# The first feed-forward product in fp32r, from high and low parts packed to rows of 128

**Profile.** How to read it: one execution, slowest core, us unless ns; L and a number is a source line. 1 busy time by engine, 2 the same in 40 slices (tenths; PEclk the granted TensorE clock), 3 DMA queues, 4 the chain that set the end, 5 groups by cost and what they waited for, 6 DMA issues and landing times. The chain is left out here.

```text
span 2879.4 us, 47965 instructions
## 1 busy us (share of the span) xinstructions
PE 2677.8 (93%) x12860; PEld 1499.6 (52%) x12860; DVE 1963.1 (68%) x2885; ACT 1902.2 (66%) x3324; POOL 472.4 (16%) x1164
## 2 busy tenths in 40 slices
PE   6999899998999988999889998899998999999978
PEld 3454465544655446554565545655455554565536
DVE  5786587855777467784767846787477884777725
ACT  3577656775567755777557775577755777557755
POOL 0122101321012310222102220023200223002220
PEclk8999999999999999999999999999999999999989
DMA  3000210012100121001210011100211002010001
GB/s 96 23 26 23 76 40 28 26 30 68 48 27 20 30 74 44 26 25 38 59 45 25 26 50 52 46 21 25 72 35 41 26 18 83 27 42 23 22 6 44
DMA packets 140936, 112.06 MB, mean 39 GB/s; under 512 B 9546, under 2 KB 135466, under 8 KB 140810
## 3 DMA queue, kind: packets, MB, share of 16 engines
q1 hardware_dynamic: 140810, 110.35, 13.3%
HBM read 51.60 MB, written 25.17 MB: 27 GB/s over the span
## 5 line engine op out<-in xcount | busy, mean ns | idle before, releaser
L551 DVE TENSOR_REDUCE MP<-PS 128x1 f32<-128x1024 f32 (+1 forms) x1024 | 1222.3, 1219 | 421.4 <-PE PS L833 419.0
L450 ACT ACTIVATE PE_<-PS 128x512 f32<-128x512 f32 x2048 | 1104.8, 594 | 409.2 <-PE PS L916 400.0
L916 PE MATMUL PS<-QA,KA 128*128 (+1 forms) x2048 | 732.4, 438 | 20.6 <-ACT PE_ L450 13.5
L833 PE MATMUL PS<-KA,QC 128*128 128x512 f32 (+1 forms) x2048 | 664.7, 431 | 19.0 <-issue 14.7
L916 PEld LDWEIGHTS PS<-QA,KA 128*128 128x128 f32 x2048 | 349.1, 190 | 553.1 <-ACT PE_ L450 464.1
L888 PE MATMUL PS<-PE_,V 128*32 128x512 f32 x4096 | 550.2, 609 | 0.1
L833 PEld LDWEIGHTS PS<-KA,QC 128*128 128x128 f32 x2048 | 378.2, 193 | 131.7 <-issue 45.3
L1014 PE MATMUL PS<-XNT,W 96*128 (+1 forms) x768 | 364.9, 628 | 19.9 <-issue 19.9
L325 POOL TENSOR_TENSOR TMP<-ST 128x4 f32<-128x4 f32 x192 | 35.9, 203 | 1922.4 <-DVE ST L582 1922.4
L1043 PE MATMUL PS<-W,T 128*128 128x192 f32 x1536 | 284.0, 339 | 39.3 <-DVE X L720 26.9
L1043 PEld LDWEIGHTS PS<-W,T 128*128 128x128 f32 x1536 | 265.4, 198 | 63.1 <-ACT T L487 56.1
(11 more groups left out here) (81 smaller groups left out, 1772.9 us busy)
## 6 DMA issues: line engine op xcount, KB each, us to landing
XL<-in_x SPq DMA_DIRECT2D x64, 384.0 KB, 3.7
XR<-in_x SPq DMA_DIRECT2D x64, 384.0 KB, 3.3
out_x<-X SPq DMA_DIRECT2D x64, 384.0 KB, 2.6
QC<-QA SPq DMA_DIRECT2D x208, 64.0 KB, 1.9
QA<-QA SPq DMA_DIRECT2D x64, 128.0 KB, 2.3
KA<-KA SPq DMA_DIRECT2D x64, 128.0 KB, 2.4
QC<-QA SPq DMA_DIRECT2D x8, 384.0 KB, 3.0
W<-in_fc SPq DMA_DIRECT2D x2, 288.0 KB
```

Source lines behind the costliest of these rows:

```text
L450: nc.scalar.activation(PE_[:, t % PS_SLOTS, :], PS[:, score_bank(j, t), :], ACT.Exp).then_inc(exp_done, 1)
L551: nc.vector.tensor_reduce(where, PS[:, bank:bank + 2, :], AX.XY, ALU.max).then_inc(max_done, 1)
L833: ins = nc.tensor.matmul(PS[:, bank + h, :], QC[:, slot * P:(slot + 1) * P], keys, start=True, stop=True)
L916: nc.tensor.matmul(PS[:, score_bank(j, t), :], KA[:, t * P:(t + 1) * P], QA[:, bass.ds(j * CH, CH)], start=True, stop=True).then_inc(s2_do ...
```

**Starting point.**

| | before |
|---|---|
| time, median of three runs | 2887.43 us (2882.75 to 2889.41) |
| span of the profiled execution | 2879.4 us |
| TensorE matmul busy | 2677.8 us (93%) |
| TensorE weight loads busy | 1499.6 us (52%) |
| VectorE busy | 1963.1 us (68%) |
| ScalarE busy | 1902.2 us (66%) |
| GpSimd busy | 472.4 us (16%) |
| attention, 480 to 520 us: TensorE, VectorE, ScalarE busy | 40.00, 31.28, 30.83 us |
| feed-forward, 720 to 740 us: TensorE, VectorE, ScalarE busy | 19.81, 16.19, 13.44 us |

**Reference program.**

```python
# layer 0
q, k, v = x @ w_q, x @ w_k, x @ w_v                  # 24 columns each
x = gamma * (softmax(q @ k.T) @ v) @ w_o + x
# layer 1, sequence s = the normalised tokens in the direction that was picked
xn = (x - mu) / sqrt(var + eps) * norm_w + norm_b
h = s @ fc1_w.T + fc1_b                              # 192 -> 384
h = conv1d(h, conv_w, 3 taps, one channel each) + conv_b
out = x + (gelu(h) @ fc2_w.T + fc2_b)                # 384 -> 192
# directions: 0 row by row, 1 and 2 column by column, 3 columns from the last to the first
```

**Patch.** The scaled weights are split into a high part `WH` in fp32r and the rest, `WL`. The normalised tokens are split likewise when they leave PSUM: ScalarE writes the high part in fp32r, and VectorE subtracts it from the same bank and writes the low part (`low_xnt`). The 192 channels now lie as 128 and 64 rows: part 0 holds the high parts of channels 0 to 127, part 1 the high and the low parts of channels 128 to 191 in one tile of 128 rows, part 2 the low parts of channels 0 to 127. Each block of the hidden layer is the sum of six fp32r products (three parts by `WH` and `WL`) where it was two fp32 products. In attention the normalisations and the copies move a few steps ahead, and what waited for the copy waits for the low part.

```diff
+NORM_AFTER = (18, 19, 21, 22)
+XNT_AFTER = (25, 31)
...
-        XNT = sb("XNT", [HC, 2, L])
+        XNT = sb("XNT", [P, 3, L], F32R)
...
+        for tile, given in ((NWC, nwc), (NBC, nbc), (W1, fc1)):
...
+            loads += [part(0, 0, HC, 0, 0), part(HC, 0, P - HC, 1, 0),
+                      part(0, 1, C - P, 1, P - HC), part(C - P, 1, C - P, 1, P - HC)]
...
+        def xnt_part(k, c):
+
+            return by_column(XNT[0:part_rows(k), k, :])[:, :, bass.ds(c * RW, RW)]
+
+        def xnt_low_part(k, c):
+
+            tile = XNT[:, 2, :] if k == 0 else XNT[C - P:P, 1, :]
+            return by_column(tile)[:, :, bass.ds(c * RW, RW)]
...
-                        if t in (19, 21, 23, 25):
-                            normalise(b, j - 1, (t - 19) // 2)
-                        if t in (27, 31):
-                            copy_xnt(b, j - 1, 0 if t == 27 else 1)
+                        if t in NORM_AFTER:
+                            normalise(b, j - 1, NORM_AFTER.index(t))
+                        if t in XNT_AFTER:
+                            copy_xnt(b, j - 1, XNT_AFTER.index(t))
...
+            nc.vector.tensor_copy(WH[:, :, :], W1[:, :, :]).then_inc(w1_high, 1)
+            dve.wait_ge(w1_high, 1)
+            nc.vector.tensor_tensor(WL[:, :, :], W1[:, :, :], WH[:, :, :].bitcast(F32), ALU.subtract).then_inc(setup, 2)
...
+            def low_xnt(b, c, k):
+
+                dve.wait_ge(xnt_a, b * (2 * NCH) + c * 2 + (k + 1))
+                carry(dve)
+                nc.vector.tensor_tensor(xnt_low_part(k, c), turned(k), xnt_part(k, c).bitcast(F32),
+                                        ALU.subtract).then_inc(xnt_low, 1)
...
+                    if with_out and (u == min(13, units - 1) or units == 0):
+                        low_xnt(b, j - 1, 0)
                     if with_out and (u == min(14, units - 1) or units == 0):
                         sum_weighted(b, j - 1)
+                    if with_out and u == max(units - 1, 0):
+                        low_xnt(b, j - 1, 1)
...
-                            if with_out and q == 7:
-                                transpose_xn(b, j - 1, 1)
+                            if with_out and q in (6, 7):
+                                transpose_xn(b, j - 1, q - 6)
...
-                    if with_out and q == 6:
-                        transpose_xn(b, j - 1, 0)
...
-                            for k in range(2):
-                                ins = nc.tensor.matmul(place(m), W1[:, k, m * P:(m + 1) * P], view(k),
-                                                       start=(k == 0), stop=(k == 1))
+                            for k, part in enumerate((0, 1, 0)):
+                                for weights in (WH, WL):
+                                    ins = nc.tensor.matmul(place(m), weights[:, part, m * P:(m + 1) * P], view(k),
+                                                           start=(k == 0 and weights is WH), stop=(k == 2 and weights is WL))
                             ins.then_inc(fc1_done, 1)
```

More of the change, by code:

```diff
@@ L57, in conv_seq_two_layers @@
         NWB = sb("NWB", [P, C])
-        NWC = sb("NWC", [HC, 2])
-        NBC = sb("NBC", [HC, 2])
+        NWC = sb("NWC", [P, 2])
+        NBC = sb("NBC", [P, 2])
         NB0 = sb("NB0", [P, C])
-        W1 = sb("W1", [HC, 2, DIN])
+        W1 = sb("W1", [P, 2, DIN])
+        WH = sb("WH", [P, 2, DIN], F32R)
+        WL = sb("WL", [P, 2, DIN], F32R)
         FB1 = sb("FB1", [P, M1])
@@ L157, in conv_seq_two_layers @@
         xnt_a = sem("xnt_a")
+        xnt_low = sem("xnt_low")
+        w1_scaled = sem("w1_scaled")
+        w1_high = sem("w1_high")
         g_ready = sem("g_ready")
@@ L183, in conv_seq_two_layers @@
             (WQKV[:, :, :], wqkv), (WO[:, :], wo), (gam[:, :], gamma), (NWB[:, :], nwb), (NB0[:, :], nb0),
-            (NWC[:, :], nwc), (NBC[:, :], nbc), (W1[:, :, :], fc1), (FB1[:, :], fc1b), (CW[:, :, :], cw),
+            (FB1[:, :], fc1b), (CW[:, :, :], cw),
             (CB[:, :], cb), (W2[:, :, :], fc2), (B2[:, :], fc2b), (SW1[:, :, :], sw1), (SB1[:, :], sb1),
@@ L187, in conv_seq_two_layers, with part @@
         ]
+        for tile, given in ((NWC, nwc), (NBC, nbc), (W1, fc1)):
+            def part(at, k, count, of, start):
+                if len(tile.shape) == 3:
+                    return tile[at:at + count, k, :], given[start:start + count, of, :]
+                return tile[at:at + count, k:k + 1], given[start:start + count, of:of + 1]
+            loads += [part(0, 0, HC, 0, 0), part(HC, 0, P - HC, 1, 0),
+                      part(0, 1, C - P, 1, P - HC), part(C - P, 1, C - P, 1, P - HC)]
         NW = len(loads)
@@ L204, in ahead_bank, with part_rows, by_column, turned @@
             return (0, 2, 0, 6, 0, 6)[k] if isinstance(quarter, int) and quarter == 0 else 0
+        def part_rows(k):
+            return (P, C - P)[k]
+        def by_column(tile):
+            return tile.rearrange("p (w h) -> p w h", h=HH)
+        def xnt_part(k, c):
[3 more added lines that the diff above has]
+            return by_column(tile)[:, :, bass.ds(c * RW, RW)]
+        def turned(k):
+            return PS[0:part_rows(k), 7, :].rearrange("p (h w) -> p w h", w=WW)
         def carry(engine):
@@ L218, in _ @@
             for dst, src in loads:
-                sp.dma_start(dst, src).then_inc(wload, 16)
+                sp.dma_start(dst, src, allow_slow_non_contiguous=True).then_inc(wload, 16)
             def load_x(n, c):
@@ L400, in copy_xnt @@
                 act.wait_ge(xnt_done, b * (2 * NCH) + c * 2 + (k + 3))
-                nc.scalar.activation(XNT[:, k, :].rearrange("p (w h) -> p w h", h=HH)[:, :, bass.ds(c * RW, RW)],
-                                     PS[0:HC, 7, :].rearrange("p (h w) -> p w h", w=WW), ACT.Copy).then_inc(xnt_a, 1)
+                nc.scalar.activation(xnt_part(k, c), turned(k), ACT.Copy).then_inc(xnt_a, 1)
             def normalise(b, j, t):
@@ L520, in _ @@
             for k in range(2):
-                nc.vector.tensor_scalar(W1[:, k, :], W1[:, k, :], NWC[:, k:k + 1], None, ALU.mult).then_inc(setup, 1)
+                nc.vector.tensor_scalar(W1[:, k, :], W1[:, k, :], NWC[:, k:k + 1], None, ALU.mult).then_inc(w1_scaled, 1)
+            dve.wait_ge(w1_scaled, 2)
+            nc.vector.tensor_copy(WH[:, :, :], W1[:, :, :]).then_inc(w1_high, 1)
+            dve.wait_ge(w1_high, 1)
+            nc.vector.tensor_tensor(WL[:, :, :], W1[:, :, :], WH[:, :, :].bitcast(F32), ALU.subtract).then_inc(setup, 2)
             dve.sem_inc(setup, 1)
@@ L687, in turn @@
                             gradient_input(b)
+                            low_xnt(b, NCH - 1, 0)
                         if c == 5:
                             gradient_sums(b)
+                if b is not None:
+                    low_xnt(b, NCH - 1, 1)
                 if n is not None:
@@ L778, in _ @@
                 for k in range(2):
-                    ins = nc.tensor.matmul(PS[:, 0, m:m + 1], W1[:, k, m * P:(m + 1) * P], NBC[:, k:k + 1],
-                                           start=(k == 0), stop=(k == 1))
+                    ins = nc.tensor.matmul(PS[:, 0, m:m + 1], W1[0:part_rows(k), k, m * P:(m + 1) * P],
+                                           NBC[0:part_rows(k), k:k + 1], start=(k == 0), stop=(k == 1))
             ins.then_inc(wb1, 1)
@@ L851, in output_projection @@
                     pe.wait_ge(pvs_ready, b * NCH + j + 2)
-                    pe.wait_ge(xnt_a, b * (2 * NCH) + j * 2)
+                    pe.wait_ge(xnt_low, b * (2 * NCH) + j * 2)
                 pe.wait_ge(x1_ready, b * (2 * NCH) + j * 2 + (h + 2))
@@ L871, in transpose_xn @@
                 else:
-                    pe.wait_ge(xnt_a, b * (2 * NCH) + j * 2 + 1)
+                    pe.wait_ge(xnt_low, b * (2 * NCH) + j * 2 + 1)
+                    carry(pe)
                 for t in range(TC):
-                    ins = nc.tensor.transpose(PS[0:HC, 7, t * P:(t + 1) * P], XN[:, t, k * HC:(k + 1) * HC], ident[:, :])
+                    ins = nc.tensor.transpose(PS[0:part_rows(k), 7, t * P:(t + 1) * P],
+                                              XN[:, t, k * P:k * P + part_rows(k)], ident[:, :])
                 ins.then_inc(xnt_done, 1)
@@ L967, in turn @@
                             pe.wait_ge(g_ready, b + 1)
-                            pe.wait_ge(xnt_a, b * (2 * NCH) + 2 * NCH - 1)
+                            pe.wait_ge(xnt_low, b * (2 * NCH) + 2 * NCH - 1)
                             nc.tensor.matmul(PS[:, 7, 0:NT], wdiff[:, :], GG[:, :], start=True, stop=True)
@@ L991, in feed_forward @@
                     pe.wait_ge(v_ready, n * NCH + (NCH + 1))
-                pe.wait_ge(xnt_a, b * (2 * NCH) + 2 * NCH)
+                pe.wait_ge(xnt_low, b * (2 * NCH) + 2 * NCH)
                 pe.wait_ge(dir_ready, b * 2 + 2)
```

**Outcome.** The edit hardly moved the run time (+0.36%).

| | before | after |
|---|---|---|
| time, median of six runs | 2884.71 us (2878.34 to 2889.41) | 2894.08 us (2888.46 to 2900.66) |
| span of the profiled execution | 2879.4 us | 2889.0 us |

The ratio of after to before is 1.0036, with a 95% interval of 1.0022 to 1.0049. The change makes the kernel slower by about 10 us, and the two profiled spans differ by 9.6 us as well, so the traces can be compared stage by stage.

The account below looks back on a forecast made before the run. TensorE was taken to set the pace where the change acts, but only in half of the chunks. From 2887 us, 48 gained and 15 charged (13 for subtractions, 2 for setup) gave 2854 us, range 2822 to 2898.

Parts of the forecast that it names:

- The feed-forward gain: Feed-forward loop and the two chunks ahead of it: fp32r products save about 6 us an image, 48 us over eight images.
- the charge for the rest: Outside the feed-forward: 13 us for subtractions on VectorE that do not hide and 2 us for the setup, 15 us.
- Most of the 128 subtractions on VectorE hide in attention: Attention: subtractions of about 0.7 us mostly hide, as VectorE is busy 31 of 40 us and TensorE all of them.
- The charge of 1.6 us an image for what the subtractions do not hide: VectorE: the part of the 128 subtractions that does not hide costs 1.6 us an image, 13 us in all.
- 2 us for the setup: Setup: the change costs 2 us there, given without further terms.
- the 0.215 that the forecast used: Feed-forward first product: each fp32r product takes 0.215 us, so eighteen take 3.9 us against 5.2 us for twelve fp32 passes.
- an even chunk gains: Even feed-forward chunks: nothing waits in front of the first product, so each gains 1.3 us, three times an image.
- the odd chunk gains nothing: Odd feed-forward chunks: the second product waits for gelu behind two table loads of 1.28 us; gain near nothing.
- The stretch ahead of the first second product: Two chunks ahead of the feed-forward loop: 2 us from the low-clock first and 1.3 from the other, 3.3 an image.
- The way that would have made it slower, tokens read 64 elements apart: Feed-forward, direction 0: reads at fp32 pace make products 7.7 us instead of 5.2, time about 3010 us; chance 15%.

**Why the prediction was wrong.**

The forecast was faster, 2854 us from 2887; the kernel became slower, 2894 us from 2885. The feed-forward gain was right in kind, 33 us where 48 were forecast; what failed above all is the charge for the rest, 15 us in the prediction and 43 us in the trace. The measured time lies inside the stated range, 2822 to 2898, near its slow end, but the way it moved was wrong. Of the 43 us between the forecast and the measured difference, 15 are the smaller gain, 14 the moved steps in attention (25 lost, 11 won), 7 the setup, 5 the turn and 2 the rest.

**The main cause.** The change moves the four normalisations of a chunk from the score tiles 19, 21, 23, 25 to 18, 19, 21, 22. The exponentials of the scores run in pairs on ScalarE, and the step behind tile 18 puts a normalisation of 0.55 us between the two of a pair; TensorE then waits 0.38 us for the second, the one wait of the chunk that was not there before. This lengthens each middle chunk of attention from 27.66 to 28.21 us, 25 us in the eight images. That the moved steps do it was shown in both directions: with the old steps put back in the changed kernel the chunk is 27.65 us and the kernel takes 2873.98 us, 12 us under the kernel before; with the new steps alone in the kernel before the chunk is 28.22 us and it takes 2906.88 us. The steps also shorten the last chunk of an image, by 11 us in all, and that is kept when only the middle chunks get the old steps. The two runs move the four normalisations, the copies and the first turning of the tokens together; that it is the step behind tile 18 is read from TensorE's wait, which is there with the new steps and gone with the old. The prediction put these steps at nothing and gave no reason, though they stood in the diff.

**"Most of the 128 subtractions on VectorE hide in attention": right.** With the subtractions in and the old steps the middle chunk is as long as before, while VectorE's busy time rises from 22.46 to 23.82 us of 27.65. Instructions on an engine with free time cost nothing there; a shift on one that TensorE waits for did.

**The charge of 1.6 us an image for what the subtractions do not hide: wrong, by the turn.** The turn, in which the next image is projected and the scan direction is picked, grew from 38.6 to 41.2 or 41.5 us in six of the seven images that prepare a next one; over the execution that is 18 us. VectorE decides the scan direction there, and two subtractions of 0.68 us stand in its chain. Where the clock does not fall early, the turn is 0.9 to 1.2 us longer with them (39.5 us in one image of the changed kernel, 39.8 in the kernel with the old steps, another order in the turn and one load for each tensor), and the last turn, which prepares no image, is 24.7 us with them and 23.5 without. So the subtractions by themselves come to 8 to 10 us, within the 13 us that were charged; no run takes them alone out, so their share is argued. The remaining 1.4 to 1.7 us in each of six images, 8 to 10 us in all, stand beside a stretch at the low clock, 1.2 GHz of 2.4: the mean granted clock over the last 16 us of the turn is 0.73, where it was 0.99 over the last 19 us before, and eight transposes in it take 1.92 us instead of 1.05. In the kernel with the new steps alone, without a subtraction, the images with the fall took 40.3 to 40.6 us and those without it 38.7. The prediction had no term for a fall of the clock in the turn. Why the clock falls early in one image and not in another stays open: when the wait in front of the fall was cut from 1.50 to 0.86 us by another order on VectorE, the clock fell early all the same in five of seven images, their turns took 41.5 to 41.6 us, and the kernel 2892.77.

**"2 us for the setup": wrong, 8.6 us.** Nine more loads on one queue, half a microsecond each, put the first weights' product from 12.24 to 17.99 us, and splitting the weights adds 0.56 and 0.96 us on VectorE. With one load for each tensor the start was 4.6 us shorter.

**The gain: 33 us where 48 were forecast.** The eighteen fp32r products take 4.2 us and not 3.9, since the pace is 0.234 us and not the 0.215 that the forecast used; that is half an fp32 pass, and the row it named, two scores taken ahead in 0.40 us, gives 0.20. So an even chunk gains 1.0 us and not 1.3. That the odd chunk gains nothing, because gelu waits behind two table loads of 1.28 us, was right, and it gives a little back: from one second product to the next, the step of the even chunk went from 10.56 to 9.60 us and that of the odd one from 11.05 to 11.33, so a pair from 21.6 to 20.9 us, while the weight load's wait for gelu grew from 0.44 to 1.35 us. The last image, which takes no scores ahead, gained nothing there: its three pairs took 58.0 us before and 58.5 after. The stretch ahead of the first second product gained 2.4 us an image and not 3.3.

**The way that would have made it slower, tokens read 64 elements apart, was not met.** In the first two chunks of all eight images, where the records of the new product give the shape of what is read, it is one run of 512 elements; a read by row would be 8 by 64. The direction is one for a whole image. The Trainium skill, "SBUF — State Buffer", section "Door 1", on accesses that leave a 16-byte line, is neither borne out nor refuted: no run here shows such a read by the new product.

With the old steps in the middle chunks, the other order in the turn and one load for each tensor the product does pay: 2856.04 us, ratio 0.9893 (0.9871 to 0.9915), close to the forecast's 2854 us, but by other terms: it has 11 us from the shorter last chunks of attention, which the forecast didn't hold, and still pays 11 us for the turn and 8 in the gaps between the images.

**What to carry to other kernels.**

Price every line of a diff that moves work on an in-order engine, not only the lines that add or remove it: 0.55 us put between two instructions that the pacing engine waits for, 48 times, cost 25 us of a gain of 33. Where an engine works in pairs and waits behind each pair, put the extra work into the wait. A side engine's spare time has to be read stage by stage: the same subtraction was free in attention, while the turn, where that engine carries the chain, is about 1 us longer with two of them.

**What the hardware showed that was not expected.**

The lower clock came and went with small shifts, and from image to image of one kernel. With the other order in the turn, five of seven images fell to it some 27 us into the turn (a mean granted clock of 0.56 over the last 16.5 us of the one shown) and took 41.5 to 41.6 us; two fell some 32 us into it and took 39.8 and 40.1. With the same order, the old steps and one load for each tensor, one image fell early and took 41.6 us, and six kept the full clock to within half a microsecond of the turn's end and took 39.7 to 40.1. The wait in front of the gradient products was 0.85 to 0.87 us in all of them. So the price goes with the moment: a fall 25 to 27 us into the turn cost 1.6 to 1.9 us, in one image of the kernel with the old steps 3.3, and one from 32 us on cost nothing that shows. The Trainium skill, "TensorE: Matmul & The Clock Gate", section "HAM oscillation — how this bites in real kernels", says that in a loop of matmuls waits for data between the bursts drop the array to its lower clock again and again. The traces agree that such falls come in stretches with waits, here a turn in which TensorE was busy 29.93 of 39.77 us even at the full clock; they don't show which wait decides.

An fp32r product of 512 columns took 0.234 us in a train of eighteen with a weight load each, against two passes of 0.43 us for an fp32 product. Three of them are thus cheaper than one in fp32: 0.70 against 0.86 us.
